# A vision tower kernel: dense heads with the keys on the partitions, another plan of tiles in two chunks, and the first lists in halves

### Which function is being tuned?

```python
q = (x @ Wq_pk).reshape(b, n, P, HEADS, DIM_KEY).transpose(2, 0, 1, 3, 4)
sim = jnp.einsum('pbnhd,pkhd->pbnhk', q, pk_keys)          # two axes of 64 keys for each of 8 heads
scores, idx = jax.lax.top_k(sim, 16)
score = (scores[0][..., :, None] + scores[1][..., None, :]).reshape(b, n, HEADS, 256)
final_scores, pk_idx = jax.lax.top_k(score, 16)
w = jax.nn.softmax(final_scores, axis=-1)                  # 16 of 4096 rows for each token and head
k = jnp.einsum('bnhk,bnhkd->bnhd', w, keys_table[ind])
v = jnp.einsum('bnhk,bnhkd->bnhd', w, values_table[ind])
out = softmax(causal(q2 @ k.T)) @ v                         # q2 = x @ Wq, then @ Wo
h = layernorm(h + out)
```

### What was edited?

The heads' sums of keys and values get a buffer of their own instead of sharing that of the scores. Chunk 1 now works on four tiles instead of three, chunk 2 on three instead of four; tile 1's and tile 4's lists are asked for outside of the layers, and the last layer's `front` moves from the second half to the first. Tile 0's lists are made four heads at a time. In the dense stage a step covers 128 rows of the table for all four heads instead of 512 rows for one: the pairs' sums come out with the table's rows on the partitions, so the four transposes and their eviction go; a threshold is subtracted from the scores beforehand, the mask compares with zero, and the exponential's shift is a constant that a factor per head makes good. Of the four gathered heads two are summed on VectorE instead of through diagonal matrices on TensorE.

```diff
-        KVs = sim
+        KVs = sb(1024)
...
-            front(0, 0, 0, 1)
+            first()
             weigh(0, 0)
             begin(1)
             spectrum(L, 0)
-            chunk(1, [(None, (1, 1, 1, 1), (0, 0), 1), ((0, 0), (2, 0, 2, 1), (1, 1), 1), (None, None, None, 0),
-                      ((1, 1), (3, 1, 3, 1), None, 0)], 2)
+            front(1, 1, 1, 1)
+            chunk(1, [(None, None, (0, 0), 0), ((0, 0), (2, 0, 2, 1), (1, 1), 0), ((1, 1), (3, 1, 3, 1), (2, 0), 1), ((2, 0), None, None, 1)], 3)
+            front(4, 0, 0, 2)
+            chunk(2, [((3, 1), (5, 1, 1, 2), (4, 0), 1), idle, ((4, 0), (6, 0, 2, 2), (5, 1), 0), ((5, 1), (7, 1, 3, 2), None, 0)], 6)
...
-            with eng.Fori(2, CH - 1) as c:
+            with eng.Fori(3, CH - 1) as c:
...
# TensorE, the last layer of a chunk
                     if mu is None:
                         project(6)
                         if sub == 0:
                             x_back(lam, 1)
+                        if nxt is not None and sub == 0:
+                            turn(*nxt)
                         project(7).then_inc(s["pf"], 1)
+                        if nxt is not None and sub == 0:
+                            query(*nxt)
...
# TensorE, dense: a step
-                mm(TB[t % 2][:, :], simT[n % 2][:, y * 128:y * 128 + 128], Sel[:, q * 512:q * 512 + 512], start=True, stop=True).then_inc(s["dz"], 1)
-            def flip(t):
-                pe.wait_ge(s["dw"], t + 1)
...
-                for k in range(4):
-                    last = tr(RB[0][:, k * 128:k * 128 + 128], EB[t % 3][:, k * 128:k * 128 + 128], ident)
-                last.then_inc(s["dt"], 1)
+                mm(TB[t % 2][:, :], Sel[:, c * 128:c * 128 + 128], simT[n % 2], start=True, stop=True).then_inc(s["dz"], 1)
...
+                for y in range(WH):
+                    last = mm(PB[:, y * 128:y * 128 + 128], EB[t % 3][:, y * 128:y * 128 + 128], Tab[y][:, c * 128:c * 128 + 128],
+                              start=False, stop=(c == STEPS - 1), skip_group_check=True)
...
# ScalarE, dense
-            def flip(t):
-                act.wait_ge(s["dt"], t + 1)
...
-                cp(WT[t % 2], RB[0][:, :]).then_inc(s["dv"], 1)
-                cp(EB[t % 3], TB[t % 2][:, :], ACT.Exp, bias=nb[:, o:o + 1]).then_inc(s["dx"], 1)
+                cp(EB[t % 3], TB[t % 2][:, :], ACT.Exp, bias=shift).then_inc(s["dx"], 1)
...
# VectorE, the recurrence of chunk 1: the sums of heads 0 to 2 come first, 5 to 7 after it
+                edge = isinstance(c, int) and c == 1
-                meanwhile(0)
+                meanwhile(*((0, 1, 2) if edge else (0,)))
...
# VectorE, tile 0's lists
+                for z in range(2):
+                    h0 = 4 * z
+                    top16(step, simv, Av, Iv, [*range(h0, h0 + 4), *range(8 + h0, 12 + h0)])
+                    candidates(step, h0, h0 + 4)
+                    step(V.tensor_copy(pos_ps[:, z * 64:z * 64 + 64], posu[:, z * 64:z * 64 + 64]))
+                    rows_of(step, 0, z)
...
+            def front(f, k, col, hc):
+                front_a(f)
+                if f == TC:
...
+                    head_sum(f - 1, 1 - k, 5)
+                    head_sum(f - 1, 1 - k, 6)
+                    front_b(f, k)
+                    head_sum(f - 1, 1 - k, 7)
...
# VectorE, dense
-                V.scalar_tensor_tensor(EB[t % 3], TB[t % 2][:, :], th[:, o:o + 1], EB[t % 3], ALU.is_ge, ALU.mult).then_inc(s["dw"], 1)
+                V.scalar_tensor_tensor(EB[t % 3], TB[t % 2][:, :], 0.0, EB[t % 3], ALU.is_ge, ALU.mult).then_inc(s["dw"], 1)
...
+                def row_sum(n, h):
+                    g = J0 + n
+                    held(dve, slot[h], 512 * J0 + 256 * (n + 1))
...
+                    chain(V.tensor_tensor(kv3, kv3, w_r[:, h * TOPK:h * TOPK + TOPK].unsqueeze(2).to_broadcast([128, TOPK, 128]), ALU.mult), 2.3)
...
+                    V.tensor_reduce(KV2[g % 2].rearrange("p (c h d) -> p c h d", c=2, h=H)[:, :, h, :],
+                                    kv.rearrange("p (k c d) -> p c d k", k=TOPK, c=2), AX.X, ALU.add).then_inc(s["bd"], 1)
+                    weave(3.6)
...
-PACE = 2.0
+PACE = 1.75
```

More of the change, by code:

```diff
@@ L238, in vision_tower @@
         Tab = [wb(4096) for _ in range(WH)]
-        EB, WT, DG = [wb(512) for _ in range(3)], [wb(512) for _ in range(2)], [wb(1024) for _ in range(2)]
+        EB, DG = [wb(512) for _ in range(3)], [wb(1024) for _ in range(2)]
         KV2, simT, hs4 = [wb(1024) for _ in range(2)], [wb(512) for _ in range(2)], [wb(64) for _ in range(4)]
-        S17, C17, th, nb, rz, t17 = wb(64), wb(32), wb(2 * WH), wb(2 * WH), wb(2 * H), wb(2 * WH)
-        pay_r, pos_r = RB[1][:, 0:GH * NC], RB[1][:, GH * NC:GH * NC + GH * TOPK]
+        raw, zero, shift = wb(512), wb(128), wb(1)
+        S17, C17, gap, grow, rz, t17 = wb(64), wb(32), wb(2 * WH), wb(2 * WH), wb(2 * H), wb(2 * WH)
+        pay_r, pos_r, w_r = RB[1][:, 0:GH * NC], RB[1][:, GH * NC:GH * NC + GH * TOPK], RB[1][:, 264:264 + GV * TOPK]
         ND = BP - J0
@@ L272, in schedule @@
             front, weigh, attend, heads, dense = part("front"), part("weigh"), part("attend"), part("heads"), part("dense")
+            first = part("first")
             def chunk(c, plan, last, more=True):
@@ L284, in schedule @@
             spectrum(0, 0)
-            chunk(0, [(None, None, None, 0)] * L, None, False)
-            front(0, 0, 0, 1)
+            idle = (None, None, None, 0)
+            chunk(0, [idle] * L, None, False)
+            first()
             weigh(0, 0)
@@ L812, in dense @@
                     old, nxt = (g - 1, (g - 1) % 2), g + 1
-                    flip(t)
                     if t + 2 < ND * STEPS:
                         pairs(t + 2)
[L816 to L819, removed]
+                    collect(t)
                     if nxt < BP:
                         if q == 0:
+                            pe.wait_ge(s["st_e"], n + 1)
                             turn(nxt, nxt % 2, 0, 0)
@@ L833, in dense @@
                             ask()
+                        if q == 28:
+                            pe.wait_ge(s["fr_qe"], nxt + 1)
+                            pe.wait_ge(s["av_e"], g)
+                            pack(nxt)
+                    if q == 1 and n >= 1:
+                        rows(n - 1, GH - 1)
                     if q == 4:
@@ L840, in dense @@
                             stage(*old)
-                collect(ND * STEPS - 1)
+                    if q == 24:
+                        rows(n, GV)
                 rows(ND - 1, GH - 1)
@@ L850, in last_keys, with first @@
                     pe.wait_ge(s["od"], WH * (i - J0 + 1))
-                    pe.wait_ge(s["og"], GH * (i - J0 + 1))
-                pe.wait_ge(s["st_e"], min(i - J0 + 3, ND))
-                pe.wait_ge(s["fr_qe"], i + 2 if i + 2 < BP and i + 2 <= J0 else i + 1)
+                    pe.wait_ge(s["og"], (GH - GV) * (i - J0 + 1))
+                    pe.wait_ge(s["bd"], GV * (i - J0 + 1))
+                if i + 2 < BP:
+                    pe.wait_ge(s["fr_hT"], i + 3)
                 turn_keys(i, k)
-            schedule(pe, dict(begin=begin, spectrum=spectrum, layer=layer, recur=recur, front=front, attend=attend, dense=dense))
+            def first():
+                front(0, 0, 0, 1)
+            schedule(pe, dict(begin=begin, spectrum=spectrum, layer=layer, recur=recur, front=front, attend=attend, dense=dense, first=first))
         @block.scalar
@@ L963, in layer @@
                                 out_t(*tile)
[L964 to L973, removed]
                     if mu is None:
+                        if tile is not None and here:
+                            root(*tile)
+                        if nxt is not None and sub == 0:
+                            take(*nxt)
                         if sub == 0:
                             x_back(lam, 1)
+                        if nxt is not None and sub == 0:
+                            turn(*nxt)
                         act.wait_ge(s["pf"], u + 1)
                         cp(Pt[:, sub * 512:sub * 512 + 512], PB[:, :]).then_inc(s["p_e"], 1)
+                        if nxt is not None and sub == 0:
+                            query(*nxt)
                         continue
@@ L1068, in look @@
                     last = cp(sim[:, n * 512:n * 512 + 512], FB[1 + n][:, :])
+                if isinstance(f, int) and f >= J0:
+                    for ax in range(2):
+                        last = cp(raw[:, ax * 256:ax * 256 + 256], FB[1 + ax][:, GH * 64:H * 64])
                 last.then_inc(s["fr_se"], 1)
@@ L1147, in diagonal, with keep @@
                     last.then_inc(s["dg"], 1)
-            def keep_head(n, h):
+            def keep(n, heads_, ready, src, name):
                 g = J0 + n
-                y = h - GH
                 act.wait_ge(s["rzr"], n + 1)
@@ L1155, in keep_head, with keep_dense, keep_row @@
                     act.wait_ge(s["av_p"], g - 1)
```

(124 more changed lines are left out.)

164 lines of the change are left out of this document (74 added, 90 removed).

### What did one profiled run look like?

How to read it: one execution, slowest core, us unless ns; L and a number is a source line. 1 busy time by engine, 2 the same in 40 slices (tenths; PEclk the granted TensorE clock), 3 DMA queues, 4 the chain that set the end, 5 groups by cost and what they waited for, 6 DMA issues and landing times.

```text
span 5737.6 us, 81880 instructions
## 1 busy us (share of the span) xinstructions
PE 4111.9 (72%) x27770; PEld 3491.9 (61%) x27770; DVE 3356.5 (58%) x8674; ACT 1950.4 (34%) x4782; POOL 3659.3 (64%) x3846
## 2 busy tenths in 40 slices
PE   7885888767774887657776787747786687721998
PEld 6774777656663776546665676646675566621776
DVE  0003364576648666476667765477666766486663
ACT  3431433233321333223332333213332333200665
POOL 0000477477776777777777777777777777777654
PEclk8886888778776887778877787768787788755998
DMA  3211334323333233333333243333333233232111
GB/s 109 65 60 51 94 114 118 93 89 112 113 108 98 73 109 103 102 102 112 113 112 102 59 114 110 105 102 111 112 91 93 87 112 113 74 122 53 46 38 31
DMA packets 292422, 534.22 MB, mean 93 GB/s; under 512 B 158448, under 2 KB 217728, under 8 KB 284080
## 3 DMA queue, kind: packets, MB, share of 16 engines
q0 software_dynamic: 122880, 251.90, 17.1%
q1 hardware_dynamic: 169136, 277.09, 14.8%
HBM read 475.61 MB, written 53.10 MB: 92 GB/s over the span
## 4 chain that ended last, share of the span: by engine, by line
POOL 31%; PE 29%; DVE 18%; issue 16%; DMA 3%; ACT 3%; SPq 0%; DVEq 0%; POOLq 0%; ACTq 0%
POOL arena L1699 31%; PE bank L536 4%; PE bank L467 4%; PE bank L494 3%; DVE arena L1442 3%; ACT arena L864 2%; PE bank L583 2%; PE bank L568 2%; PE bank L768 2%; PE bank L788 2%; PE bank L520 1%; DVE arena L1360 1%; DVE arena L1369 1%; DVE arena L1363 1%; PE bank L775 1%
## 5 line engine op out<-in xcount | busy, mean ns | idle before, releaser
L1699 POOL DMA_INDIRECT arena<-in_kvtab,arena x3584 | 3416.9, 953 | 1869.6 <-issue 1086.0
L864 ACT ACTIVATE arena<-bank 128x512 f32<-128x512 f32 (+12 forms) x3772 | 1463.4, 425 | 3088.4 <-PE bank L467 766.2
L467 PEld LDWEIGHTS bank<-arena 128*64 128x64 f32 x9216 | 797.6, 167 | 78.7 <-issue 78.2
L467 PE MATMUL bank<-arena 128*64 128x48 f32 x9216 | 815.3, 272 | 41.3 <-ACT arena L864 41.3
L1444 DVE TENSOR_REDUCE arena<-arena 128x128 f32<-128x2048 f32 x224 | 821.3, 3667 | 34.4 <-DVE arena L1442 2.5
L1442 DVE TENSOR_TENSOR arena<-arena,bank 128x2048 f32<-128x2048 f32 x224 | 511.2, 2282 | 530.0 <-DMA arena<-in_kvtab,arena 518.1
L536 PE MATMUL bank<-arena 96*128 96x256 f32 x2048 | 537.6, 412 | 57.1 <-DVE arena L1244 43.8
L864 ACT ACTIVATE arena<-arena 128x128 f32<-128x128 f32 (+6 forms) x592 | 307.9, 563 | 612.8 <-DVE arena L1269 485.5
L536 PEld LDWEIGHTS bank<-arena 96*128 96x128 f32 x2048 | 404.6, 206 | 130.9 <-DVE arena L1244 37.5
L583 PE MATMUL bank<-arena 128*128 128x48 f32 x3072 | 445.5, 317 | 0.0
L583 PEld LDWEIGHTS bank<-arena 128*128 128x128 f32 x3072 | 443.4, 235 | 0.0
(11 more groups left out here) (209 smaller groups left out, 5079.3 us busy)
## 6 DMA issues: line engine op xcount, KB each, us to landing
arena<-in_fwt SPq DMA_DIRECT2D x32, 4608.0 KB, 15.7
arena<-in_kvtab,arena POOLq DMA_INDIRECT x3840
modes_mixed<-arena SPq DMA_DIRECT2D x192, 192.0 KB
arena<-modes_mixed SPq DMA_DIRECT2D x96, 384.0 KB
modes_relu<-arena SPq DMA_DIRECT2D x48, 288.0 KB, 2.6
arena<-modes_relu SPq DMA_DIRECT2D x48, 288.0 KB
arena<-in_kvwide SPq DMA_DIRECT2D x4, 2048.0 KB, 16.7
arena<-in_w1bd SPq DMA_DIRECT2D x32, 128.0 KB
```

What stands on the lines that cost most here:

```text
L467: last = mm(mixed[64 * g:64 * g + 64, k2, :, y:y + 3], Wv[:, (4 * f + k) * K2 + y, :], Sv[:, 4 * f + k, :, :, y].unsqueeze(2).to_broadcast ...
L864: return A_(o, i, f, **kw)
L1699: nc.gpsimd.indirect_dma_start(KV[:, (h % 4) * 2048 + j * 128:(h % 4) * 2048 + j * 128 + 128], None, T["kvtab"], bass.IndirectOffsetOnAxis ...
```

### What were the times without the change?

| what | value |
|---|---|
| median of 3 runs | 5721.52 us (5719.59 to 5733.2) |
| the profiled execution's own time, its span | 5739.69 us, 5737.6 us |
| busy: PE, DVE, ACT, POOL | 4111.9, 3356.5, 1950.4, 3659.3 us |
| chain that ended last | POOL 31%, PE 29%, DVE 18%, issue 16% |
| window 5300 to 5400 us: PE, DVE, ACT, POOL busy, clock | 91.55, 64.05, 67.47, 59.00 us, 0.96 |
| window 5600 to 5738 us: PE, DVE, ACT, POOL busy, clock | 111.46, 41.85, 79.02, 57.19 us, 0.89 |
| one head's multiply and reduction on DVE (L1442, L1444) | 2282 and 3667 ns |
| starts of the second mixing of a new chunk (chain) | 1202, 1867, 2526, 3185, 3847, 4500 us |

### What did the forecast say?

Gathers on GpSimd were taken to set the pace up to the dense stage, and to bind there once TensorE was relieved. The sum was 5721 - 50 - 70 = 5601 us, range 5555 to 5665.

### Faster or slower?

The edit saved 1.0% of the run time.

The kernel takes 5673.16 us (median of 4 runs, 5659.01 to 5682.79) against 5727.36 us before (5719.59 to 5742.15); the ratio is 0.9899, 95% interval 0.9873 to 0.9924. That is 54 us less, where 120 were forecast. The profiled execution took 5659.01 us, its span is 5657.2 us. Tiles are numbered from 0 in the order of their gathers; a hole is a stretch in which the gather queue stands and waits.

What follows compares the result with a forecast made beforehand.

Steps and rivals of the forecast that it cites:

- 120 were forecast: Whole kernel: 50 us less ahead of the dense stage and 70 us less in it, from 5721 to 5601 us.
- the stated range: Whole kernel: predicted time between 5555 and 5665 us, around 5601.
- Later chunks keep their pace: Chunks after the new wait near 1,220 us: neither gain nor loss, so the net 50 us stays.
- the strongest way to slower: Third layer's earlier front and dense stage's full VectorE order stall TensorE 20 us in seven chunks: 5745 us; slower 0.08.
- Net I take 50 us: Before the dense stage: earlier first list and filled holes of 38.05 and 68.1 us, less a new wait, gain 50.
- 50 were expected: Tile 4 needs chunk 1's result, so a new wait of some 50 us opens at 1,220 us.
- The halves' 13 us: Tile 0's first list needs half the selections and one half of the row search: an estimated 13 us less.
- Then the gathers bind: Dense stage: 256 gathers at 1.25 us take 320 us, plus a 30 to 40 tail; 375 with imperfect overlap.
- the dense stage's 70 us: Dense stage: falls from about 445 us to 375, a gain of 70.
- 280 were expected: Dense stage: TensorE falls to about 280 us as flips go and half the gathered rows' sums move to VectorE.
- over nine tenths: Dense stage before the change: TensorE is busy for over nine tenths of about 445 us.

### Why was the prediction wrong in its size, and right in its direction by luck?

The measured gain of 54 us (ratio 0.9899), to 5673.16 us and so above the stated range, comes for the most part from a step that the prediction gave nothing: the front of a tile (its scores and lists) in the last layer of a chunk, moved from that layer's second half to its first. With that alone put back the kernel took 5718.14 us, ratio 0.9986 to the kernel before, so the move is worth some 45 us (50 by the ratios). The two parts that the prediction counted, 50 us from the new plan of tiles and tile 0's lists in halves and 70 from the dense stage, brought nothing that can be told from zero and about 10, where zero is not excluded. That the kernel became faster at all, as forecast, was luck: most of what was counted on did not come, and what came was named only as a risk.

**"Later chunks keep their pace" was the step that missed the gain.** That gathers set the pace between the first list and the dense stage was right: 1.25 us each, 160 us a tile. But the prediction read the small holes of each chunk, in which the gather queue stands, as fixed. By the traces most of them go back to the wait for one instruction. In the last layer ScalarE took the square root in the normalization of the attended tile (the root) only after the evictions of the next half, and VectorE stood for it before it could select the next tile's lists, and only then sum the head whose slot the gathers wait for. Here is VectorE around tile 10 before, in a timeline: the last sum of tile 9, the reciprocal after the root, the selection of tile 11, and the sum that frees the slot:

```profile
2336.35 3.58 DVE L1444 TENSOR_REDUCE arena<-arena 128x128 f32<-128x2048 f32 x1
...
2379.42 0.16 DVE L1495 RECIPROCAL arena<-arena 128x1 f32<-128x1 f32 x1 [7.80 <-ACT arena L864]
...
2389.24 2.13 DVE L1357 MAX8 arena<-arena 128x8 f32<-128x64 f32 x16 [9.14 <-ACT arena L864]
...
2407.82 3.58 DVE L1444 TENSOR_REDUCE arena<-arena 128x128 f32<-128x2048 f32 x1
```

After:

```profile
2310.18 3.58 DVE L1489 TENSOR_REDUCE arena<-arena 128x128 f32<-128x2048 f32 x1
...
2346.98 0.16 DVE L1540 RECIPROCAL arena<-arena 128x1 f32<-128x1 f32 x1 [0.38 <-ACT arena L868]
...
2355.90 2.12 DVE L1369 MAX8 arena<-arena 128x8 f32<-128x64 f32 x16 [8.24 <-ACT arena L868]
...
2374.49 3.58 DVE L1489 TENSOR_REDUCE arena<-arena 128x128 f32<-128x2048 f32 x1
```

ScalarE before, in the same stretch of its timeline: VectorE had asked for the root at 2371.6 us, but seven evictions of 96x256 and one of 128x512 came first, and a table load:

```profile
2371.83 0.65 ACT L864 ACTIVATE arena<-bank 96x256 f32<-96x256 f32 x2 [0.22 <-PE bank L494]
2372.81 0.65 ACT L864 ACTIVATE arena<-bank 96x256 f32<-96x256 f32 x2 [0.33 <-PE bank L494]
2373.68 1.40 ACT L864 ACTIVATE arena<-bank 96x256 f32<-96x256 f32 x3 [0.22 <-PE bank L494]
2377.16 0.60 ACT L864 ACTIVATE arena<-bank 128x512 f32<-128x512 f32 x1 [2.08 <-PE bank L536]
2377.78 1.28 ACT L864 ACT_TABLE_LOAD   x1
2379.07 0.35 ACT L864 ACTIVATE arena<-arena 128x1 f32<-128x1 f32 x2
```

From the end of the first to the end of the last of VectorE's four lines it is 71.5 us before and 64.3 after. The gathers need that slot some 80 us after their tile began: before it came 5.5 us late, after it was there. From tile 7 to the dense stage the waits for the root sum to 53.5 us before and 10.1 after, to 49.9 with the front put back alone and 12.2 with the plan put back alone. The difference of some 40 us is close to the 45 us that the front costs when it is put back. All eight profiles divide in the same way: in the three with the front in the second half the waits for the root are 50 to 55 us, those for a slot 49 to 69, and the stretch takes 3,433 to 3,450 us; in the five with it in the first half they are 10 to 12 and 9 to 35, and it takes 3,398 to 3,415. Whether the root ahead of the evictions would do without the earlier lists was not tried. The prediction named this very move as the strongest way to slower, by 20 us in each of seven chunks (which added to 5601 is 5741 us, not its 5745); the kernel with the move was the faster one.

**"Net I take 50 us" for the plan and the halves came to nothing.** With the plan put back alone the kernel took 5673.3 us, against 5673.16. The forecast was right up to tile 4, which started 58 us sooner (1281 instead of 1339 us), with the hole of 38.05 us in tile 0 cut to 9.95, that of 68.1 in chunk 1's recurrence to 16.5, and a new wait of 37.4 us where 50 were expected. What it left out is a second new wait, of 50.7 us in tile 5, and that is made of TensorE's work in chunk 2. Tile 5's sums stand behind the attention of tile 4 in VectorE's order, and TensorE came to that only in its third layer. VectorE waited for it, in the timeline after:

```profile
1511.47 1.29 DVE L1516 TENSOR_TENSOR arena<-bank,arena 128x512 f32<-128x512 f32 x2 [60.48 <-PE bank L718]
```

and so did the gathers, in POOL's timeline:

```profile
1573.86 0.95 POOL L1768 DMA_INDIRECT arena<-in_kvtab,arena  x1 [50.73 <-DVE arena L1489]
```

Tile 6 then started 5 us sooner than before, not 58. In the first chunks a gather that started early gained nothing, because the layers that had to use its rows were no earlier.

**The halves' 13 us were right for the first list and wrong for the end.** The first gather came at 570.59 us instead of 586.53; 3.5 of these 16 us had been there since chunk 0, whose end came that much sooner in this profile, so the halves account for 12.5. But the softmax's exponential of tile 0 waits for all eight heads, which are ready only after both halves' row searches, and ScalarE does it ahead of chunk 1: of chunk 1's matmuls the first that waits for ScalarE started at 599.73 us with the halves and at 574.54 with only them put back, after a wait of 50.66 us instead of 27.76. The kernel with only the halves put back took 5648.77 us against 5713.31 for the kernel before beside it; that ratio, 0.9886, is not above the 0.9899 with them.

**"Then the gathers bind" failed, and with it 60 of the dense stage's 70 us.** The prediction took the new dense stage as paced by its 256 gathers, 375 us with all; it took 440, after 449 before. With the dense stage alone as changed the ratio was 0.9983 (interval 0.9960 to 1.0007), some 10 us. The busy times moved as forecast in direction: TensorE's in the stage from 395 to 337 us (280 were expected), VectorE's from 240 to 281. But the gathers do not bind while they wait 77 us for lists. A tile's lists are made on VectorE, in an order fixed with the masks, the softmax and now the two row sums, and the masks need a matmul and an exponential each; so the tile passes in turn through stretches in which VectorE waits for the next score and others in which TensorE waits for the next mask. TensorE was busy for 395 of 449 us before, 88% of the stage (the prediction read over nine tenths) and 94% of the tile shown, so it could be read as the only limit; with its work taken away the loop through VectorE showed at the same length, 104.7 us a tile where 103 stood before. Two runs weigh it. With VectorE's row sums cut to one row, 10 us less busy time on VectorE shortened a tile by 9; with three quarters of the matmuls with the table left out, 16 us less on TensorE shortened it by 7. The change took 15 us of TensorE's busy time from a tile and put 11 on VectorE, and the two nearly cancel. What the stage did gain lies behind its last list, which came here before, in POOL's timeline:

```profile
5595.91 0.94 POOL L1716 DMA_INDIRECT arena<-in_kvtab,arena  x1 [20.97 <-DVE arena L1603]
```

From it to the end the stage took 142 us before and 122 after (from 5535.22 us), while the part ahead of it grew from 308 to 318. Behind it no next list is made on VectorE, and TensorE's busy time there fell from 115 to 91 us.

### What carries over to other kernels?

Where a queue is held up by a few microseconds in each pass of a loop, follow each hole back to the instruction that frees it: here a square root of one column, and the lists behind it, held up by eight evictions in an in-order engine, were worth more than the rewrite of a whole stage. An engine that is busy for nine tenths of a stage need not be the only limit: before work is moved from it to a second engine, add up the loop through that second engine in its program order, waits included. Work that is brought forward pays only if everything that must consume it comes forward as well.

### What did the runs show of the hardware?

TensorE lost clock when it was relieved. In the dense stage after the change it stands for 8.51 us while VectorE makes the rows of the next list and normalizes the attended tile, and the next matmuls run at half speed: the same pair takes 2.08 us, and later 1.02. Timeline of PE, after:

```profile
5318.37 1.12 PE L770 MATMUL bank<-arena 128*128 128x512 f32 x2
5319.33 1.05 PE L781 MATMUL bank<-arena 128*128 128x128 f32 x8
5328.89 2.08 PE L770 MATMUL bank<-arena 128*128 128x512 f32 x2 [8.51 <-DVE arena L1555]
...
5335.23 1.02 PE L770 MATMUL bank<-arena 128*128 128x512 f32 x2
```

Two stretches of the same tile, by windows (columns as above); the clock granted is 0.50 in the first, the level of 1.2 GHz, and 1.00 in the second, that of 2.4 GHz:

```profile
5328.00:5332.00 4.00, 3.11 (x8) 2.08 (x9) 1.60 (x4) 2.57 (x6) 2.85 (x4) 0.50 0.24 57
5350.00:5362.00 12.00, 12.00 (x81) 9.06 (x80) 9.95 (x68) 6.08 (x12) 9.03 (x10) 1.00 0.22 56
```

Over the stage the pairs' mean rose from 605 to 661 ns and that of the matmuls with the table from 278 to 289 ns, which is 26 us (256 times 56 ns and 1024 times 11) of the 81 that the flips had cost; the clock granted over the stage fell from 0.94 to 0.88. The longer the pairs waited for VectorE in all, the lower it was: with three quarters of the matmuls with the table left out they waited 99.5 us and took 727 ns at a clock of 0.81, after the change 67.6 us and 661 ns at 0.88, with VectorE's row sums cut 49.8 us and 642 ns at 0.89. The Trainium skill, page "TensorE: Matmul & The Clock Gate", section "Part 1: The HAM clock gate", gives 1.2 GHz for an engine that has idled and 2.4 for one that is warm; the trace agrees, 2.08 against 1.02 us for the same pair.
